# Expert tiles of 256 and 128 rows in turn, with the next rows turned in mid-tile

### Which function is being tuned?

```python
def _moe(x, rw, rb, w1, b1, w2, b2):
    T = x.shape[0] * x.shape[1]
    xf = x.reshape(T, D)
    router_weights = jax.nn.softmax(xf @ rw + rb, axis=-1)
    topw, topi = jax.lax.top_k(router_weights, K)
    topw = jax.nn.softmax(topw, axis=-1)
    combine = jnp.zeros((T, E), xf.dtype).at[jnp.arange(T)[:, None], topi].add(topw)
    h = jax.nn.gelu(jnp.einsum('td,edf->etf', xf, w1) + b1[:, None, :], approximate=False)
    eo = jnp.einsum('etf,efd->etd', h, w2) + b2[:, None, :]
    out = jnp.einsum('etd,te->td', eo, combine)
    return out.reshape(x.shape)
```

### Which lines change?

Rows are counted in units of 128. The first tile of each expert is no longer fixed for all eight, only for experts 0 and 1, with one unit each; the other units are given out at run time. There are 39 units: 15 tiles of two units and 9 of one (tile 0, and the odd tiles from 1 to 15), 24 tiles in all, in straight code without loops. The next tile's rows are turned after the first half of the up products. The rows and w1 of tile n+1 are issued ahead of w2 of tile n. The table of tiles is counted at the end of the attention part and filled in the expert stage, and the third tile's weights and rows are now read from it. For a tile of 128 rows, the split of the hidden rows is done for two quarters at once, so that the operation keeps its 512 elements.

```diff
-SLOT_TILES = (TOP * B * S + E * (GROUP - 1)) // GROUP
+UNIT = P
+UNITS = (TOP * B * S + E * (UNIT - 1)) // UNIT
+FIXED = 2
+SINGLE = E - 1
+DOUBLE = (UNITS - FIXED - SINGLE) // 2
+SLOT_TILES = FIXED + SINGLE + DOUBLE
+SIZE = [1 if n == 0 or n % 2 and n < 2 * (SINGLE + 1) else GT for n in range(SLOT_TILES)]
...
             sp.wait_ge(w1_lo_ready, QUARTERS)
-            fetch_first(2, 0)
+            sp.wait_ge(table_ready, 1)
+            e, at = expert(2), source(2)
+            fetch_first(e, 2)
...
+            for n in range(2, last_tile):
+                rows_and_first(n + 1)
+                rest_of_tile(n)
+                if n > 2:
+                    last_bias(n - 1)
...
                         for k in range(KC):
-                            last = pair_products(up_bank[q][:, m * GROUP:(m + 1) * GROUP], [w[i][:, k, f * P:(f + 1) * P] for w in (w1_hi, w1_lo)],
-                                                 [r[i][:, k, :] for r in (rows_hi, rows_lo)], k == 0, k == KC - 1)
+                            last = pair_products(up_bank[q][:, m * w:(m + 1) * w], [weights[i][:, k, f * P:(f + 1) * P] for weights in (w1_hi, w1_lo)],
+                                                 [r[i][:, k, 0:w] for r in (rows_hi, rows_lo)], k == 0, k == KC - 1)
...
-            with pe.Fori(0, LOOPED) as j:
-                for i in (1, 0):
-                    n = j * 2 + 2 - i
-                    up(n, i)
-                    turn(n + 1, 1 - i, j + 2)
-                    down(n - 1, 1 - i)
+            for n in range(1, last_tile - 1):
+                up(n, range(0, 2))
+                turn(n + 1)
+                up(n, range(2, QUARTERS))
+                down(n - 1)
...
-                        last = act.activation(hidden[:, f, :], up_bank[q][:, m * GROUP:(m + 1) * GROUP], ACT.Gelu, bias=b1_e[i][:, f:f + 1])
+                        last = act.activation(hidden[:, f, 0:w], up_bank[q][:, m * w:(m + 1) * w], ACT.Gelu, bias=b1_e[i][:, f:f + 1])
                     last.then_inc(hidden_ready, 1)
-                    act.drain()
-                    act.activation(hidden_hi[i][:, 2 * q:2 * q + 2, :], hidden[:, 2 * q:2 * q + 2, :], ACT.Copy).then_inc(hidden_hi_ready, 1)
+                    if (q + 1) % at_once == 0:
+                        act.drain()
+                        f = slice(2 * (q + 1 - at_once), 2 * q + 2)
+                        act.activation(hidden_hi[i][:, f, 0:w], hidden[:, f, 0:w], ACT.Copy).then_inc(hidden_hi_ready, at_once)
...
+            for n in range(1, last_tile - 1):
+                step(n, range(0, 2))
+                rows_high(n + 1)
+                step(n, range(2, QUARTERS))
+                second_high(n)
```

More of the change, by code:

```diff
@@ L35 @@
 REGION = 2 * B * S
-EXPERT_TILES = REGION // GROUP
-SLOT_TILES = (TOP * B * S + E * (GROUP - 1)) // GROUP
[L39 to L43, removed]
+UNIT = P
+EXPERT_UNITS = REGION // UNIT
+NO_UNIT = E * EXPERT_UNITS
+UNITS = (TOP * B * S + E * (UNIT - 1)) // UNIT
+FIXED = 2
+SINGLE = E - 1
+DOUBLE = (UNITS - FIXED - SINGLE) // 2
+assert UNITS - FIXED == 2 * DOUBLE + SINGLE
+SLOT_TILES = FIXED + SINGLE + DOUBLE
+SIZE = [1 if n == 0 or n % 2 and n < 2 * (SINGLE + 1) else GT for n in range(SLOT_TILES)]
+assert SIZE.count(1) == FIXED + SINGLE and SIZE[1] == 1 and SIZE[-1] == GT
+PLACES = DOUBLE + SINGLE
+PLACE_OF_TILE = {n: p for p, n in enumerate([n for n in range(FIXED, SLOT_TILES) if SIZE[n] == GT] + [n for n in range(FIXED, SLOT_TILES) if SIZE[n] == 1])}
+CLASSES = 2 * E
+ODD_KEYS, NO_KEY = 100, 1000
+X_TILES = E * REGION // GROUP + 1
 TOKEN, EXPERT, SHARE = D, D + 1, D + 2
@@ L226, in build, with attention_part @@
         tile_source = sb("tile_source", [P, PLACES], I32)
+        table = {name: sb(f"table_{name}", shape) for name, shape in (("ends", [P, 2, E]), ("key", [P, PLACES]), ("step", [P, CLASSES]), ("halves", [P, 2, SINGLE]))}
         stacks, first_halves = stacks_and_halves(ctx, nc, ("q_stack2", "k_stack2", "q_stack0", "k_stack0"),
                                                  (("e_w1_hi0", [P, KC, FF]), ("e_w1_lo0", [P, KC, FF]), ("e_w2_hi0", [P, FC, D]), ("e_w2_lo0", [P, FC, D])))
-        shared = (ident, minus_half, eps, w1, w2, w1_next, w2_next, b1_expert, tile_expert, tile_source)
+        shared = (ident, minus_half, eps, w1, w2, w1_next, w2_next, b1_expert, tile_expert, tile_source, table)
         attention_part(nc, t, x_rows, slots_x, *shared, stacks, first_halves)
         moe_part(nc, t, out, x_rows, slots_x, *shared, first_halves)
-def attention_part(nc, t, x_rows, slots_x, ident, minus_half, eps, w1, w2, w1_next, w2_next, b1_expert, tile_expert, tile_source, stacks, first_halves):
+def attention_part(nc, t, x_rows, slots_x, ident, minus_half, eps, w1, w2, w1_next, w2_next, b1_expert, tile_expert, tile_source, table, stacks, first_halves):
     with ExitStack() as ctx:
@@ L309, in attention_part @@
         filler = sb("filler", [P, GT, ROW])
-        iota_s = sb("iota_s", [P, MORE + 2])
+        iota_s = sb("iota_s", [P, PLACES])
         counts = sb("counts", [P, E])
[L312 to L318, removed]
+        fixed_i, units_i, rests_i = sb("fixed_i", [P, E], I32), sb("units_i", [P, E], I32), sb("rests_i", [P, 2, E], I32)
+        rests, ends_before = sb("rests", [P, 2, E]), sb("ends_before", [P, 2, E])
+        fixed, base, start = sb("fixed", [P, E]), sb("base", [P, E]), sb("start", [P, E])
+        first_unit = sb("first_unit", [P, CLASSES + 1])
+        none_left, odd_key = sb("none_left", [P, DOUBLE]), sb("odd_key", [P, 1])
+        over, broken, too_many, rank_of = (sb(name, [P, SINGLE]) for name in ("over", "broken", "too_many", "rank_of"))
+        over_i, halves_i = sb("over_i", [P, SINGLE], I32), sb("halves_i", [P, 2, SINGLE], I32)
         chosen = sb("chosen", [P, TOP, TILES, E])
@@ new lines, in count_units @@
+            def count_units():
+                ends, key = table["ends"], table["key"]
+                doubles, singles = iota_s[:, 0:DOUBLE], iota_s[:, 0:SINGLE]
+                dve.tensor_scalar(fixed[:], iota_e[:], float(FIXED), None, ALU.is_lt)
+                dve.tensor_scalar(fixed_i[:], iota_e[:], float(FIXED), None, ALU.is_lt)
+                dve.tensor_scalar(first_unit[:, CLASSES:], iota_s[:, 0:1], float(NO_UNIT), None, ALU.add)
+                then(dve.scalar_tensor_tensor(out=counts[:], in0=iota_e[:], scalar=-float(REGION), in1=next_slot[:], op0=ALU.mult, op1=ALU.add))
+                dve.scalar_tensor_tensor(out=base[:], in0=iota_e[:], scalar=float(EXPERT_UNITS), in1=fixed[:], op0=ALU.mult, op1=ALU.add)
+                then(dve.tensor_scalar(units_i[:], counts[:], float(UNIT - 1), None, ALU.add))
+                then(dve.tensor_scalar(units_i[:], units_i[:], UNIT.bit_length() - 1, None, ALU.logical_shift_right))
+                then(dve.tensor_tensor(units_i[:], units_i[:], fixed_i[:], ALU.max))
+                then(dve.tensor_tensor(units_i[:], units_i[:], fixed_i[:], ALU.subtract))
+                dve.tensor_scalar(rests_i[:, 0], units_i[:], 1, None, ALU.logical_shift_right)
+                then(dve.tensor_scalar(rests_i[:, 1], units_i[:], 1, None, ALU.bitwise_and))
+                then(dve.tensor_copy(rests[:], rests_i[:]))
+                for step, src, dst in ((1, rests, ends), (2, ends, ends_before), (4, ends_before, ends)):
+                    dve.tensor_copy(dst[:, :, 0:step], src[:, :, 0:step])
+                    then(dve.tensor_tensor(dst[:, :, step:], src[:, :, step:], src[:, :, :-step], ALU.add))
+                n_doubles, n_singles = ends[:, 0, E - 1:E], ends[:, 1, E - 1:E]
+                dve.tensor_tensor(over[:], singles, n_singles.to_broadcast([P, SINGLE]), ALU.subtract)
+                dve.tensor_tensor(start[:], ends[:, 0], rests[:, 0], ALU.subtract)
+                dve.tensor_tensor(none_left[:], doubles, n_doubles.to_broadcast([P, DOUBLE]), ALU.is_ge)
+                dve.tensor_scalar(odd_key[:], n_doubles, -1.0, float(ODD_KEYS + SINGLE), ALU.mult, ALU.add)
+                then(dve.scalar_tensor_tensor(out=first_unit[:, E:CLASSES], in0=rests[:, 0], scalar=2.0, in1=base[:], op0=ALU.mult, op1=ALU.add))
+                dve.tensor_scalar(over_i[:], over[:], 0.0, None, ALU.max)
+                dve.tensor_scalar(broken[:], over[:], 0.0, None, ALU.is_ge)
+                dve.tensor_scalar(ends[:, 1], ends[:, 1], float(ODD_KEYS), None, ALU.add)
+                dve.tensor_tensor(key[:, 0:DOUBLE], none_left[:], odd_key[:].to_broadcast([P, DOUBLE]), ALU.mult)
+                then(dve.scalar_tensor_tensor(out=first_unit[:, 0:E], in0=start[:], scalar=-2.0, in1=base[:], op0=ALU.mult, op1=ALU.add))
+                dve.tensor_scalar(halves_i[:, 0], over_i[:], 1, None, ALU.logical_shift_right)
+                dve.tensor_scalar(halves_i[:, 1], over_i[:], 1, None, ALU.bitwise_and)
+                dve.tensor_tensor(key[:, 0:DOUBLE], key[:, 0:DOUBLE], doubles, ALU.add)
+                then(dve.tensor_tensor(table["step"][:], first_unit[:, 1:], first_unit[:, :-1], ALU.subtract))
```

(220 more changed lines are left out.)

194 lines of the change are left out of this document (73 added, 121 removed).

### What does the profiler show before the change?

The page is one execution under the profiler, slowest core; times in us unless marked ns, Lnnn a source line. Parts: engine busy times, 40 slices in busy tenths (PEclk is TensorE's granted clock), DMA queues, the critical chain, the costliest instruction groups (busy, mean ns, idle before and its releaser), DMA issues. The chain is left out here.

```text
span 1183.0 us, 28106 instructions
## 1 busy us (share of the span) xinstructions
PE 1069.2 (90%) x9431; PEld 901.0 (76%) x9431; DVE 847.9 (72%) x2555; ACT 766.8 (65%) x1606; POOL 520.6 (44%) x737
## 2 busy tenths in 40 slices
PE   7788888889999999999989988988989999999981
PEld 7466656668888888887767766765779999999980
DVE  2777888877766566666777777665548888888866
ACT  4365576667666666656656666655539888989853
POOL 4355555422221223435666445543342444545454
PEclk9799999999999999999999999999989999999995
DMA  8566755855455444336574965551555877778735
GB/s 162 91 94 150 92 102 88 103 77 65 64 63 90 55 60 54 62 52 134 101 98 78 139 128 91 91 83 55 218 196 178 242 229 238 238 234 246 233 64 152
DMA packets 110097, 147.60 MB, mean 125 GB/s; under 512 B 22432, under 2 KB 93984, under 8 KB 104096
## 3 DMA queue, kind: packets, MB, share of 16 engines
q1 hardware_dynamic: 99760, 133.77, 54.2%
q0 software_dynamic: 8352, 10.80, 4.8%
q10 hardware_dynamic: 1872, 1.60, 1.1%
HBM read 73.54 MB, written 21.62 MB: 80 GB/s over the span
## 5 line engine op out<-in xcount | busy, mean ns | idle before, releaser
L1091 ACT ACTIVATE probs<-s 128x384 f32<-128x384 f32 (+1 forms) x512 | 264.4, 540 | 137.1 <-PE s L839 126.6
L1173 DVE TENSOR_REDUCE neg_max<-s 128x2 f32<-128x512 f32 x256 | 168.5, 688 | 65.6 <-PE s L811 58.7
L839 PE MATMUL s<-q_stack,k_stack 98*128 98x256 bf16 (+1 forms) x1024 | 174.9, 260 | 20.1 <-ACT probs L1091 18.7
L670 POOL TENSOR_SCALAR_AFFINE_SELECT probs<-probs 128x256 f32<-128x256 f32 x256 | 105.9, 422 | 166.0 <-ACT probs L1091 165.4
L1170 DVE CUSTOM_DVE_ANT_0 s<-s,mask_qk 128x256 f32<-128x256 f32 x256 | 114.0, 445 | 54.5 <-PE s L808 44.3
L839 PEld LDWEIGHTS s<-q_stack,k_stack 98*128 98x128 bf16 x1024 | 88.1, 98 | 47.6 <-ACT probs L1091 31.8
L861 PE MATMUL pv<-probs,v 128*32 128x256 f32 (+1 forms) x2048 | 110.1, 355 | 1.7 <-POOL probs L670 1.4
L1777 DVE TENSOR_TENSOR e_hidden_lo<-e_hidden,e_hidden_hi 128x512 fp32r<-128x512 f32 x92 | 78.3, 852 | 39.0 <-ACT e_hidden_hi L1716 37.8
L1607 PE MATMUL moe<-e_w_hi,e_hidden_hi 128*128 128x256 f32 x368 | 104.5, 284 | 0.5 <-DVE e_hidden_lo L1777 0.5
L1607 PE MATMUL moe<-rows_hi,e_w_hi 128*128 128x256 f32 x368 | 103.7, 282 | 1.1 <-DVE rows_lo L1773 1.1
L1607 PE MATMUL moe<-rows_hi,e_w_lo 128*128 128x256 f32 x368 | 103.2, 280 | 0.0
(11 more groups left out here) (251 smaller groups left out, 3014.7 us busy)
## 6 DMA issues: line engine op xcount, KB each, us to landing
k_stack<-k_part SPq DMA_DIRECT2D x192, 128.0 KB, 4.3
w<-in_expert_w SPq DMA_DIRECT2D x24, 1024.0 KB, 5.2
q_stack<-q_part SPq DMA_DIRECT2D x180, 128.0 KB, 6.2
w_next<-in_expert_w SPq DMA_DIRECT2D x20, 1024.0 KB, 5.1
rows<-slots_x SPq DMA_DIRECT2D x23, 256.0 KB, 2.7
slots_x<-filler SPq DMA_DIRECT2D x8, 518.0 KB
cT<-in_context SPq DMA_DIRECT2D x16, 256.0 KB, 6.3
e_b<-in_expert_b SPq DMA_DIRECT2D x23, 128.0 KB, 3.6
```

Source lines behind the costliest of these rows:

```text
L670: pool.affine_select(out=blocks, in_=blocks, compare_op=ALU.is_ge, fill=0.0, base=0, pattern=[[0, TILES], [1, P]], channel_multiplier=-1). ...
L839: last = pe.matmul(dst[:, kt * S:kt * S + S - q0], k[:, kt * P:(kt + 1) * P], q[:, q0:S], start=True, stop=True)
L1091: act.activation(probs_of(n, hd)[:, 0:width], s2[hd % 2][:, 0:width], ACT.Exp, scale=SCALE).then_inc(probs_ready, 1)
L1173: dve.tensor_reduce(neg_max[:, :, hd], src[:].rearrange("p (t s) -> p t s", t=TILES), AX_X, ALU.max, negate=True).then_inc(s1_free, 1)
```

### How fast was the old version?

| what | value |
|---|---|
| median of 3 runs | 1186.64 us (1183.25 to 1190.11) |
| the profiled execution, its own time | 1184.76 us |
| span of the profile | 1183.0 us |
| expert stage, first rows fetched to last full window of TensorE | 872.9 us to about 1140 us |
| busy: PE / DVE / ACT / POOL | 1069.2 / 847.9 / 766.8 / 520.6 us |
| data moved between 900 and 1100 us | 47.21 MB, 236 GB/s |

### Faster or slower?

Change in run time: -1.5%.

The kernel after took 1168.84 us (median of 4 runs, 1165.54 to 1169.92) against 1186.36 us before: ratio 0.9846, 95% interval 0.9811 to 0.9882, so 17.5 us less. The profiled execution took 1169.92 us, its span 1168.2 us.

What follows compares the result with a forecast made beforehand. TensorE was taken to bound the expert stage: 15 x 11.5 + 9 x 8.5 = 249 us against 264, 15 us less; stalls and a later start give some back, leaving about 11 us: 1176 us, range 1165 to 1192.

Steps and rivals of the forecast that it cites:

- TensorE bounds the stage: Expert stage: TensorE fills every 20 us window with 174 matmuls, 115 ns each; 23 tiles of 256 rows take 264 us.
- A narrow product costs about 110 ns: Single tiles' 48 up products, 128 columns wide: about 110 ns each, 5.3 us up, as each still loads a 128x128 weight.
- The rival, that a narrow product takes twice the time of a wide one (1220 us): Single tiles' up products at twice 115 ns: 14 us per single tile, kernel about 1220 us; slower was given 0.25.
- 15 us from the count: Expert stage: 15 tiles at 11.5 us and 9 at 8.5 sum to 249 us, 15 us less than 264.
- About 4 us given back: Expert stage: 0.4 us of stalls per pair, seven pairs, plus 1 to 2 us as the third tile's weights await the table.
- The order of work is worth little: Expert stage: mid-tile turn only keeps shorter downs from exposing the next rows; early issue worth nothing while TensorE is full.
- What a stall costs: Pairs of tiles in the expert stage: stalls allowed at 0.4 us per pair, seven pairs.

### Why was the prediction right, and where a step of it missed?

The main cause of the gain: the expert stage is bound by TensorE, which takes 111 to 116 ns for each operation, at 128 columns as at 256, and 39 units of 128 rows in 24 tiles need 134 operations fewer than 23 tiles of 256 rows, 15.5 us. What made it possible to keep TensorE full on the uneven tiles is the order of work: the next rows turned in mid-tile, and the next tile's rows and first weights (w1) fetched ahead of this tile's second weights (w2). Both parts are needed. The forecast was 1176 us, 10 us less than before; 1168.84 us were measured, 17.5 less.

- **TensorE bounds the stage.** The prediction took it from windows with 174 operations in 20 us at the full clock, 115 ns each. Right: after, the windows of mixed tiles hold 175, and nothing else shows in TensorE's time. An operation that crosses a window's edge is counted twice there; without that it is 116 ns, which changes the sum by 0.2 us.
- **A narrow product costs about 110 ns.** The prediction took it from the 4-byte weight loads (188 ns from end to end, against 98 ns in bf16) and from transposes 111 ns apart. Right: the 128-column products start 111 ns apart, and with the single tiles' products doubled to 256 columns the kernel took 1168.76 us, against 1168.84. That columns are not what paces them is shown; that the weight load is, fits the records but was not tested apart. By the Trainium skill (TensorE: Matmul & The Clock Gate, section LDWEIGHTS (loading the stationary operand)) a load takes its columns divided by 1.2, by which an estimate for 128 columns is 107 ns; the products of this trace, one load each, start 111 ns apart, near it. The same page of the Trainium skill (section Back-to-back issue gap) has about 81 ns for a sustained 128-column matmul; the 111 ns measured here for float32r differ from that, and they decide.
- **The rival, that a narrow product takes twice the time of a wide one (1220 us).** It did not happen: narrow ones start 111 ns apart, wide ones of the kernel before 116.
- **15 us from the count.** Right: 134 operations at 116 ns are 15.5 us, out of 17.5 us measured. One term was added up wrongly: 5.3 us up, 2.8 us down and two transposes of 0.11 us make 8.3 us for a single tile, not 8.5, and with 8.3 the sum would have been 17 us. The 8.5 is 74 operations at 115 ns, and the trace bears it out: a single and a double tile together, 174 operations at 116 ns, take 20.1 us, where 8.5 and 11.5 are 20.0.
- **About 4 us given back.** This is the term that was mis-sized. The prediction allowed 0.4 us of stalls in each of seven pairs of tiles, and 1 to 2 us at the start, as the third tile's weights now wait for the table that gives the tiles to the experts. Measured: TensorE waited 0.2 us in all between 885 and 1125 us, and the start was shorter, not longer. From the first instruction of the table to the first product it took 11.9 us (870.14 to 882.0) against 14.2 us (864.14 to 878.3). This goes with the new table, part of which is filled later: it was 11.9 to 12.0 us in all five runs with it, and 13.8 us where the old table was kept and only the order of work changed. The first products also ran at the full clock, where they had run at half; that is 1.7 us and luck as far as the runs show, as with the same start but the old order of work they ran at 0.51 from 880 to 900 us. Hence 1168.84 us, not 1176.
- **The order of work is worth little: the turn a guard, the early issue nothing while TensorE is full.** Half right. On tiles of equal size the whole order is worth nothing: with the order alone the kernel took 1186.66 us. But on mixed tiles the gain hangs on it, and the prediction gave it no price. With the mixed tiles in the old order the kernel took 1217.47 us; with only the old issue order put back 1197.18 us, because w1 stood behind the other tile's w2 and ScalarE waited 40.4 us for it; with only the turn put back behind the last up product 1204.40 us, because a single tile's down products of 2.8 us did not cover the split of the next rows.
- **What a stall costs.** The prediction priced stalls at their own length. In the three runs with stalls they cost about three times that: with the turn put back, TensorE's waits were 12.4 us and the loss against the changed kernel 35.6 us, as the granted clock went to half for about 10 us behind some waits.

### What carries over to other kernels?

Where weights are reloaded for each product, count products, not columns: smaller tiles pay only as far as they remove products, and the up products here gained next to nothing from half the width (111 against 116 ns). Before tiles are made uneven, look at what each short piece used to cover (here the down products covered the split of the next rows, and a long tile covered a late w1, for which ScalarE waited only 5.6 us in all in the kernel before), and move the covered work and the loads ahead in the same change, since each half measured alone shows no gain or a loss. Price a stall of a full TensorE at more than its length, by the low-clock stretches that follow it in the trace.

### What did the runs show of the hardware that was not expected?

- Short waits can be followed by a low clock: with the turn put back, a wait of about 1.3 us at 974 us was followed by a granted clock of 0.50 until about 987 us, 11 operations in 2 us instead of 19 to 21. The same wait one pair earlier (TensorE busy 0.66 of the 2 us from 952 us) was followed by a clock of 1.00, so not every wait does it.
- The clock of the first expert products differed from run to run. With the same work ahead of them it was 1.00 in the changed kernel from 882 us on, 0.51 from 880 to 900 us with the old order of work put back, and 0.50 from 876 to 878 us, just ahead of the first product, with the wide single tiles.
